# First attention of a four-block kernel: another order for maxima, projections and scores, and a third buffer of exponentials

## The chip, the cores and the metric

One Trainium2 chip, all eight cores, each running the same program on one launch. The metric is the time of the slowest core in microseconds: a median of 1877.56 us over three runs (1875.61 to 1880.27). TensorE (PE) multiplies matrices, VectorE (DVE), ScalarE (ACT) and GpSimd (POOL) do the rest, SyncE (SP) issues the DMAs; the engines run on their own and meet at semaphores only.

## The reference

Four blocks over `x` of 4 x 1024 x 128, each of the form x + layernorm(block(layernorm(x))). The change is in the first alone:

```
q, k, v = x @ wq.T, x @ wk.T, x @ wv.T      # 16 heads of 64
q, k    = rope(q), rope(k)
scores  = q @ k.T * 64 ** -0.5, causal, 1024 x 1024 a head
out     = softmax(scores) @ v, heads joined, @ wo.T
```

Then follow a gated feed-forward block (384 hidden), a second attention (16 heads of 8, not causal) and a block of attention over the batch with eight experts, of which each core computes its own 128 rows.

## The kernel before

Every core computes the first attention for all rows. Its unit is a pair of heads: `ALL` = 4 batches x 8 pairs = 32 pairs, g = 0 to 31. The two heads lie in partitions 0 to 63 and 64 to 127, and the products of queries and keys for both run as 64-row tiles of the array next to each other. Scores stand transposed, keys by queries: key tile kt (0 to 7, 128 keys) by chunk c of 512 queries, twelve `UNITS` a pair, since the causal mask empties c = 0 from kt = 4 on. Work on a pair goes through these steps:

- `project` (L429): four products of 512 columns into the two banks of `ms`, queries (j = 0, 1) and keys (2, 3); VectorE's `turn` (L1302) reads each bank, multiplies by cosines and sines, shuffles, adds (the rope), into `qs` and `ks`.
- The operands are split in a high part of the matmul's short format and a rest: `high_part` (ScalarE, L890), `query_low_parts` (VectorE, L1337), `key_low_parts` (GpSimd, L1116), into QH, QL, KH, KL, two buffers each (u = g % 2).
- Maxima: nine `max_visit`s (L448) a pair multiply high parts only, rows as queries, into `ms`, and VectorE's `maxima` (L1343) reduces each over the keys; `ms_pair` is both banks, so a visit waits until VectorE has read the one ahead. The maxima are transposed by TensorE (`maxima`, L469), negated by ScalarE (L902) and laid as one row by SP (`max_rows`, L319).
- `scores` (L474): three products of parts and a fourth that adds the row of maxima, into `st`, two banks per chunk c; then the mask by two small products. ScalarE's `exponentials` (L923) turn them into `p0`, two buffers by kt % 2.
- `weigh` (L502): values times exponentials, into `av`. GpSimd's `add_keys` (L1122) adds the exponentials over the key tiles, `sum_keys` (L521) over the partitions; SP lays the sums as rows, VectorE inverts them, SP spreads the inverses, `scale_out` (L1371) multiplies.
- `project_out` (L531) runs in two halves in the pairs g % 8 = 1 and 2 of the next batch, VectorE's `attention_out` (L1378) reads it a pair later; in g % 8 = 4 and 5 the next batch's tokens are normalised and transposed.

Nothing reorders this: on each engine the order is that of the loop over pairs, written out by hand. TensorE's `pair(g)` (L545) steps through kt: scores of kt + 1, weighing of kt, and in between, by the tables of L69 to L76, the visits of pair g + 1 in steps 1 to 5, the values of g + 1 in step 4, its turned maxima in step 5, the projections of g + 2 in steps 5 to 7, the sum of keys at the end. Before tile kt is overwritten in `p0`, tile kt - 2 must be weighed and added:

```
gone, tile = divmod(TILES * g + kt - 2, TILES)
...
    act.wait_ge(added, (TILES - 1) * gone + max(tile, 1))
```

`take(k)` (L392) makes the next user of bank k of `ms` wait for the reader of the last one.

## Time and profile before

| | |
|---|---|
| runs, median (lowest to highest) | 1877.56 us (1875.61 to 1880.27) |
| the profiled execution's own time | 1882.89 us |
| its span, slowest core (core 0) | 1881.1 us, granted clock 0.916 |
| the other cores | 1862.2 to 1874.2 us, 0.918 to 0.929 |
| busy: PE, DVE, ACT, POOL | 81%, 57%, 34%, 40% |
| chain that ended last, by engine | PE 48%, DVE 25%, POOL 11%, issue 8%, ACT 6% |
| HBM over the span | 18 GB/s |

The page's rows say, for a line of the program, how long its instructions ran and what released them. Durations of matmuls are pipelined: two starts behind each other tell what one costs better than its own length. The granted clock is TensorE's, 1.00 for 2.4 GHz and 0.50 for 1.2 GHz; a number in between is a mixture over the stretch. Busy time is a sum over stages, so the stretch of the first attention is read by itself.

### The profile page before, as it was taken

The page shows a single profiled execution, that of the slowest core. Times are in us where ns is not written, and L with a number is a line of the kernel's source. Part 1 is how long each engine was busy: PE and PEld are TensorE (multiplying, and loading weights), DVE is VectorE, ACT ScalarE, POOL GpSimd, SP SyncE. Part 2 cuts the span into 40 slices and gives each one's busy share as a digit, 9 for nine tenths or more (in the row PEclk, how much of TensorE's full clock was granted, in tenths as well). Part 3 has the DMA queues.
Part 4 walks back from the last instruction along what each step waited for, and adds up shares of the span by engine and source line. Part 5 has one row for each costly group of instructions (what it writes and reads, how often), then busy time and mean ns, then how long its engine had stood idle before and what let it go on. Part 6 is the DMA issues. An engine that isn't in the chain of part 4 may idle for free.

```text
span 1881.1 us, 28512 instructions; the slowest of 8 cores (1862.2 to 1881.1 us)
## 1 busy us (share of the span) xinstructions
PE 1524.0 (81%) x11208; PEld 862.3 (46%) x11208; DVE 1080.4 (57%) x1954; ACT 637.6 (34%) x886; POOL 755.7 (40%) x396
## 2 busy tenths in 40 slices
PE   4888888888888888888888888888887867889577
PEld 2444444444554444455444445454445543455245
DVE  5555565566556665555665665556534786755432
ACT  1343333333223433322333333323331223566322
POOL 1445454444444445544454444444561343432000
PEclk7899899999889999999899999889998987899878
DMA  3000000000000000000000000000010300000000
GB/s 93 5 17 20 17 17 17 18 24 22 17 6 23 22 20 17 17 17 17 17 17 18 21 24 20 14 17 18 16 36 12 125 1 1 1 1 2 1 1 6
DMA packets 19972, 36.41 MB, mean 19 GB/s; under 512 B 3904, under 2 KB 13824, under 8 KB 19456
## 3 DMA queue, kind: packets, MB, share of 16 engines
q1 hardware_dynamic: 19840, 34.59, 6.4%
q8 instruction: 90, 1.47, 0.3%
q14 instruction: 42, 0.34, 0.1%
HBM read 33.50 MB, written 0.52 MB: 18 GB/s over the span
## 4 chain that ended last, share of the span: by engine, by line
PE 48%; DVE 25%; POOL 11%; issue 8%; ACT 6%; DMA 1%; DVEq 0%; ACTq 0%; POOLq 0%
DVE mx L1355 13%; PE st L491 9%; PE ms L435 8%; POOL area L1129 7%; PE ms L456 6%; PE av L513 4%; PE ms L443 3%; PE ms L540 3%; ACT area L935 3%; DVE area L1277 2%; DVE area L1252 2%; PE ms L720 2%; PE st L829 2%; DVE extra L1325 2%; POOL rstd L1114 2%
## 5 line engine op out<-in xcount | busy, mean ns | idle before, releaser
L1355 DVE TENSOR_REDUCE mx<-ms 128x2 f32<-128x1024 f32 (+1 forms) x376 | 351.7, 956 | 444.3 <-PE ms L464 245.0
L1135 POOL TENSOR_TENSOR area<-area 128x1536 f32<-128x1536 f32 (+2 forms) x192 | 402.2, 2095 | 380.6 <-ACT area L935 371.0
L935 ACT ACTIVATE area<-st 128x1024 f32<-128x1024 f32 (+3 forms) x384 | 305.5, 808 | 661.9 <-PE st L497 403.9
L491 PE MATMUL st<-parts 64*128 64x512 f32 (+3 forms) x2304 | 314.3, 376 | 70.5 <-ACT area L935 68.8
L513 PE MATMUL av<-area 128*64 128x512 f32 (+3 forms) x1536 | 322.5, 529 | 0.4 <-ACT area L935 0.4
L491 PEld LDWEIGHTS st<-parts 64*128 64x128 f32 x2304 | 187.2, 190 | 205.2 <-issue 106.1
L456 PE MATMUL ms<-parts 64*128 64x512 f32 (+1 forms) x752 | 160.6, 431 | 101.3 <-DVE mx L1355 73.1
L1252 DVE TENSOR_TENSOR extra<-ms,area 128x1024 f32<-128x1024 f32 x128 | 155.1, 1221 | 85.1 <-PE ms L435 84.6
L1114 POOL TENSOR_TENSOR rstd<-var,neghalf 128x8 f32<-128x8 f32 (+3 forms) x34 | 49.7, 1463 | 380.2 <-DVE var L1269 380.1
L435 PE MATMUL ms<-xT,w 128*128 128x512 f32 x256 | 176.0, 803 | 2.4 <-ACT xT L886 1.7
L456 PEld LDWEIGHTS ms<-parts 64*128 64x128 f32 x752 | 82.8, 195 | 204.3 <-DVE mx L1355 157.9
L491 PE MATMUL st<-parts,ones_row 64*128 64x512 f32 (+3 forms) x768 | 138.5, 350 | 0.0
L513 PEld LDWEIGHTS av<-area 128*64 128x64 f32 x1536 | 89.2, 142 | 103.2 <-issue 83.8
L1129 POOL TENSOR_TENSOR area<-area 128x1792 f32<-128x1792 f32 x32 | 127.6, 3989 | 0.0
L1128 POOL COPY area<-area 128x256 f32<-128x256 f32 x32 | 20.5, 641 | 240.8 <-ACT area L935 240.8
L886 ACT ACTIVATE area<-ms 128x512 f32<-128x512 f32 (+1 forms) x100 | 59.4, 595 | 163.7 <-PE ms L443 103.3
L1542 DVE TENSOR_REDUCE mx<-ms 128x1 f32<-128x512 f32 x128 | 85.4, 688 | 34.7 <-PE ms L720 33.9
L1325 DVE STREAM_SHUFFLE extra<-extra 128x512 f32<-128x512 f32 x128 | 88.4, 740 | 0.0
L1120 POOL TENSOR_TENSOR parts<-area,parts 128x1024 fp32r<-128x1024 f32 x32 | 75.9, 2371 | 17.5 <-ACT parts L886 17.5
L1252 DVE TENSOR_TENSOR area<-extra 128x512 f32<-128x512 f32 x128 | 81.8, 682 | 0.0
L443 PEld LDWEIGHTS ms<-w,xT 128*128 128x128 f32 x512 | 60.2, 193 | 46.8 <-issue 46.7
L443 PE MATMUL ms<-w,xT 128*128 128x128 f32 x512 | 65.6, 282 | 19.5 <-DVE mx L1355 17.0
(170 smaller groups left out, 2009.4 us busy)
## 6 DMA issues: line engine op xcount, KB each, us to landing
area<-inverse SPq DMA_DIRECT2D x64, 256.0 KB, 3.9
area<-wmoe SPq DMA_DIRECT2D x8, 514.0 KB, 12.2
w<-wl SPq DMA_DIRECT2D x32, 128.0 KB, 2.1
w<-wl SPq DMA_DIRECT2D x32, 64.0 KB, 1.8
sum_rows<-area SPq DMA_DIRECT2D x128, 2.0 KB
area<-late SPq DMA_DIRECT2D x1, 1622.5 KB, 8.5
x_all<-x_in SPq DMA_DIRECT2D x1, 1536.0 KB, 14.8
area<-rope SPq DMA_DIRECT2D x1, 1024.0 KB, 10.8
```

The costliest lines, as they stand in the source:

```text
L435: nc.tensor.matmul(take(j % 2), w0[:, kind, :], xT[:, batch_of(g) % 2, c * CH:(c + 1) * CH], start=True, stop=True).then_inc(full_dve, 1)
L443: mm = nc.tensor.matmul(to[:, i * P:(i + 1) * P], xT[:, batch_of(g) % 2, (4 * k + i) * P:(4 * k + i + 1) * P], w0[:, 2, :], start=True, st ...
L456: last[h] = nc.tensor.matmul(to[:, h, off:off + width], QH[u][r, i * P:(i + 1) * P], KH[u][r, c * CH:c * CH + width], start=True, stop=True)
L491: last[h] = nc.tensor.matmul(st_pair[c][:, h, a - c * CH:CH], k[r], q[r, a:z], start=(n == 0), stop=(n == 3))
L513: mm = nc.tensor.matmul(av[h * C0:(h + 1) * C0, a:z], v0[:, g % 2, kt, h * C0:(h + 1) * C0], p0[:, kt % 2, h, a:z], start=(kt == 0), stop= ...
L935: nc.scalar.activation(p0[:, kt % 2, :, a:z], st_pair[c][:, :, a - c * CH:CH], ACT.Exp, scale=SCALE0).then_inc(exps, 1)
L1114: nc.gpsimd.tensor_tensor(rstd[:, 0:n], var[:, 0:n], neghalf[:].broadcast_to([P, n]), ALU.pow).then_inc(rstd_ready, 1)
L1129: done = nc.gpsimd.tensor_tensor(psum_keys[:, :, P:T], p0[:, 0, :, P:T], p0[:, 1, :, P:T], ALU.add)
L1135: done = nc.gpsimd.tensor_tensor(psum_keys[:, :, cols], psum_keys[:, :, cols], p0[:, kt % 2, :, cols], ALU.add)
L1252: return nc.vector.tensor_tensor(dst, a, b, op)
L1325: nc.vector.stream_shuffle(turned[:, j % 2, 1], turned[:, j % 2, 1], SWAP).then_inc(dve_own, own.up())
L1355: last = nc.vector.tensor_reduce(columns[:, c, :, k], source[:, :, off:off + width], AX.X, ALU.max)
```

## The change

- Chunk c = 1 comes ahead of c = 0 in `UNITS`.
- `p0` has three buffers (`SPARE`), its third beside the operands; a tile waits for the one three back.
- QH, QL, KH, KL have three buffers (u = g % 3), the maxima two.
- Of pair g + 2, visits 0 to 4 run in steps 4 to 6 of pair g; of pair g + 1, visits 5 to 8 in steps 0 to 3. Visits 0, 1 and 3 go to the first half of `st` (`ON_SCORES`), the others to `ms`.
- The first scores of pair g + 1 stand at the head of step 7. Queries of pair g + 3 are projected at the end of pair g, keys of g + 2 in steps 0 and 1; the values of g + 1 ahead of the weighing of step 4, the turned maxima behind it; the sum of keys of g - 1 in step 0.
- ScalarE, GpSimd, VectorE and SP follow: high parts and low parts of g + 2, the rope in six pieces between the maxima, `scale_out(g - 1)`, the weights of g + 3.
- Ahead of the first pair, five visits of pair 1 and the queries of pair 2 are added.

```diff
-UNITS = [(kt, c) for kt in range(TILES) for c in range(kt // 4, CHUNKS)]
+
+UNITS = [(kt, c) for kt in range(TILES) for c in ((1, 0) if kt < 4 else (1,))]
...
-VISITS_IN_STEP = {1: (0, 0, 1), 2: (1, 0, 1), 3: (1, 0, 1), 4: (1, 0, 1), 5: (1, 0, 1)}
-TURN_MAXIMA, VALUES_AT = 5, 4
+EARLY_VISITS = 5
+VISITS_BEFORE = {4: (0,), 5: (1,), 6: (3,)}
+VISITS_BEHIND = {0: (5,), 1: (6,), 2: (7,), 3: (8,), 5: (2,), 6: (4,)}
+
+ON_SCORES = (0, 1, 3)
+VALUES_AT, TURN_MAXIMA, TURN_X = 4, 4, 2
...
-PROJECT_IN_STEP = {5: (0, 2), 6: (2, 3), 7: (3, 4)}
-HIGH_AFTER = {(0, 1): 0, (1, 0): 1}
-HIGH_PARTS = 2
+KEYS_IN_STEP = {0: 2, 1: 3}
+SPARE = 3
...
+        mxs = sb("mxs", [P, 2, 2, 2 * TILES])
+        mx = mxs[:, 0]
...
+        with ExitStack() as first:
+            ops0 = first.enter_context(nc.sbuf_tensor("ops0", [P, 14, T], F32R))
+            p_more = first.enter_context(nc.sbuf_tensor("p_more", [P, 2, 2, T], F32))
         parts = sb("parts", [P, 16, T], F32R)
...
+        QH, QL, KH, KL = ([ops0[:, 3 * n + u, :] for u in range(3)] for n in range(4))
+        MR = [ops0[:, 12 + u, :] for u in range(2)]
...
+        p_area = cut(4096, 4 * T).rearrange("p (b h t) -> p b h t", b=2, h=2)
+        p0 = [p_area[:, 0], p_area[:, 1], p_more[:, 0]]
...
-            for g in range(-1, ALL):
+            sp.wait_ge(rope_done, 2 * CHUNKS)
+            load_wqk0(1)
+            sp.wait_ge(values_ready, 2)
+            load_wv0(1)
+            max_rows(0)
+            sp.wait_ge(rope_done, 2 * 2 * CHUNKS)
+            load_wqk0(2)
+            for g in range(ALL):
                 if g > 0:
                     sums_to_rows(g - 1)
+                if g + 3 < ALL:
+                    sp.wait_ge(rope_done, 2 * CHUNKS * (g + 3))
+                    load_wqk0(g + 3)
+                if g > 0:
+                    spread_inverses(g - 1)
                 if g + 2 < ALL:
-                    sp.wait_ge(rope_done, 2 * CHUNKS * (g + 2))
-                    load_wqk0(g + 2)
                     sp.wait_ge(values_ready, 2 * (g + 2))
                     load_wv0(g + 2)
                 if g + 1 < ALL:
                     max_rows(g + 1)
-                if g > 0:
-                    spread_inverses(g - 1)
...
+                if n in ON_SCORES:
+                    before = [m for m in ON_SCORES if m < n]
+                    if before:
+                        pe.wait_ge(max_free, visits_before(g, before[-1]) + 1)
+                    elif g > 1:
+                        pe.wait_ge(exps, PER_PAIR * (g - 2) + unit(3, 0) + 1)
+                    else:
+                        pe.wait_ge(first_free, len(VISITS))
+                    return st_pair[0]
+                for k in range(2):
+                    take(k, by=(max_free, visits_before(g, n) + 1))
+                return ms_pair
...
                 last = [None, None]
-                if kt == 0 and c == 0:
-                    pe.wait_ge(hi_done, HIGH_PARTS * (g + 1))
+                if kt == 0 and c == 1:
+                    pe.wait_ge(hi_done, 2 * (g + 1))
                     pe.wait_ge(qlo_done, g + 1)
                     pe.wait_ge(klo_done, g + 1)
...
+                if kt == 0 and c == 0 and g + 1 < ALL:
+                    pe.wait_ge(max_free, visits_before(g + 1, ON_SCORES[-1]) + 1)
+                products = [(KH[u][:, cols], QH[u]), (KH[u][:, cols], QL[u]), (KL[u][:, cols], QH[u]), (ones_row[:], MR[g % 2])]
...
-                to = take(0, by=(sums_ready, g + 1))
+                to = take(1, by=(sums_ready, g + 1))
...
             def pair(g):
-                coming, further, visit = g + 1 < ALL, g + 2 < ALL, 0
                 for kt in range(TILES):
-
-                    for place, number in enumerate(VISITS_IN_STEP.get(kt, (0, 0, 0)) if coming else (0, 0, 0)):
-                        for _ in range(number):
-                            max_visit(g + 1, visit)
-                            visit += 1
-                        if place < 2:
-                            if kt + 1 < TILES and (kt + 1, place) in UNITS:
-                                scores(g, kt + 1, place)
-                            elif kt + 1 == TILES and coming:
-                                scores(g + 1, 0, place)
+                    if kt == TILES - 1 and g + 1 < ALL:
+                        for c in (1, 0):
+                            scores(g + 1, 0, c)
+                    visits(g + 2, VISITS_BEFORE.get(kt, ()))
+                    if kt + 1 < TILES:
+                        for c in ((1, 0) if kt + 1 < 4 else (1,)):
+                            scores(g, kt + 1, c)
+                    for n in VISITS_BEHIND.get(kt, ()):
+                        visits(g + (1 if n >= EARLY_VISITS else 2), (n,))
+                    if kt == VALUES_AT and g + 1 < ALL:
+                        values(g + 1)
                     for c in range(kt // 4, CHUNKS):
                         weigh(g, kt, c)
-                    if kt == VALUES_AT and coming:
-                        values(g + 1)
-                    if kt == TURN_MAXIMA and coming:
+                    if kt == 0 and g > 0:
+                        sum_keys(g - 1)
+                    if kt in KEYS_IN_STEP and g + 2 < ALL:
+                        project(g + 2, KEYS_IN_STEP[kt])
+                    if kt == TURN_X and g % PAIRS == PAIRS - 3 and batch_of(g) + 1 < B:
+                        transposed_x(batch_of(g) + 1)
+                    if kt == TURN_MAXIMA and g + 1 < ALL:
                         maxima(g + 1)
-                    if kt == TURN_MAXIMA and g % PAIRS == PAIRS - 3 and batch_of(g) + 1 < B:
-                        transposed_x(batch_of(g) + 1)
-                    if further:
-                        for j in range(*PROJECT_IN_STEP.get(kt, (0, 0))):
-                            project(g + 2, j)
-                sum_keys(g)
+                if g + 3 < ALL:
+                    for j in range(CHUNKS):
+                        project(g + 3, j)
                 if g > PAIRS and g % PAIRS in (1, 2):
                     project_out(batch_of(g) - 1, g % PAIRS - 1)
...
+            visits(1, range(EARLY_VISITS))
+            for j in range(CHUNKS):
+                project(2, j)
             pe.wait_ge(ops_prepared, 1)
-            for c in range(CHUNKS):
+            for c in (1, 0):
                 scores(0, 0, c)
...
+            sum_keys(ALL - 1)
...
-                gone, tile = divmod(TILES * g + kt - 2, TILES)
+                gone, tile = divmod(TILES * g + kt - SPARE, TILES)
...
                 for kt, c in UNITS:
                     exponentials(g, kt, c)
-                    if (kt, c) == (0, 1) and g > 0:
+                    if (kt, c) == (0, 0) and g > 0:
                         drain_av(g - 1, 1)
+                    if (kt, c) == (1, 0) and g > 0:
                         drain_sums(g - 1)
-                    if coming and (kt, c) in HIGH_AFTER:
-                        high_part(g + 1, HIGH_AFTER[kt, c])
-                    if (kt, c) == (VALUES_AT + 1, 1) and coming:
+                    if (kt, c) == (1, 0) and g + 2 < ALL:
+                        high_part(g + 2, 0)
+                    if (kt, c) == (3, 0) and g % PAIRS == PAIRS - 3 and batch_of(g) + 1 < B:
+                        drain_x(batch_of(g) + 1)
+                    if (kt, c) == (3, 0) and g + 2 < ALL:
+                        high_part(g + 2, 1)
+                    if (kt, c) == (4, 1):
+                        drain_av(g, 0)
+                    if (kt, c) == (VALUES_AT + 1, 1) and g + 1 < ALL:
                         values(g + 1)
-                    if (kt, c) == (TURN_MAXIMA + 1, 1) and coming:
                         minus_maxima(g + 1)
-                    if (kt, c) == (TURN_MAXIMA + 1, 1) and g % PAIRS == PAIRS - 3 and batch_of(g) + 1 < B:
-                        drain_x(batch_of(g) + 1)
-                drain_av(g, 0)
...
+            for n in range(2):
+                high_part(1, n)
...
+                pool.wait_ge(exps, PER_PAIR * g + unit(kt, 0 if kt < 4 else 1) + 1)
+                this, before = (p0[(TILES * g + k) % SPARE] for k in (kt, kt - 1))
...
-                    if kt == 1 and (g > PAIRS and g % PAIRS in (2, 3) or g % PAIRS == PAIRS - 4 and batch_of(g) + 1 < B):
+                    if kt == 2 and (g > PAIRS and g % PAIRS in (2, 3) or g % PAIRS == PAIRS - 4 and batch_of(g) + 1 < B):
 
                         inverse_roots()
-                    if kt == 3 and g + 1 < ALL:
-                        key_low_parts(g + 1)
+                    if kt == 5 and g + 2 < ALL:
+                        key_low_parts(g + 2)
                     add_keys(g, kt)
...
                 def add(j):
+
+                    if g > 0 and j == 0:
+                        dve.wait_ge(hi_done, 2 * g - 1)
+                        dve.wait_ge(qlo_done, g)
+                    if g > 0 and j == CHUNKS:
+                        dve.wait_ge(hi_done, 2 * g)
+                        dve.wait_ge(klo_done, g)
...
+            def visits(g, *numbers):
+
+                if g >= ALL:
+                    return
+                columns = mxs[:, g % 2].rearrange("p c (h i) -> p c h i", h=2)
+                for n in numbers:
+                    source = (st_pair[0] if n in ON_SCORES else ms_pair) if g > 0 else first_pairs[n % len(first_pairs)]
+                    if n == 0 and g > 1:
+                        dve.wait_ge(rows_ready, g - 1)
                     for h in range(2):
                         dve.wait_ge(max_full[h], len(VISITS) * g + n + 1)
-                    for i, c, width in tiles:
...
+                if numbers[-1] == len(VISITS) - 1:
+                    dve.wait_ge(*((max_free, len(VISITS) * g) if g > 0 else (first_free, len(VISITS))))
+                    both = [columns[:, c, :, a:a + 4] for c, a in ((0, 4), (1, 0))]
+                    tt(both[0], both[0], both[1], ALU.max).then_inc(mx_ready, 1)
...
-            turn(1)
+            visits(0, *range(len(VISITS)))
+            turn(1, *TURN_ORDER)
+            query_low_parts(1)
+            visits(1, *range(EARLY_VISITS))
+            turn(2, (0, 0), (0, 1))
             dve.wait_ge(x_loaded, DMAS)
             for g in range(ALL):
                 half_out = g > PAIRS and g % PAIRS in (2, 3)
                 next_tokens = g % PAIRS == PAIRS - 4 and batch_of(g) + 1 < B
+                turn(g + 2, (1, 0), (2, 0))
                 if half_out:
                     attention_out(g % PAIRS - 2)
                 if next_tokens:
                     moments(TILES, lambda i: x_all[:, (batch_of(g) + 1) * TILES + i, :])
-                if g >= 2:
-                    scale_out(g - 2)
-                if g + 1 < ALL:
-                    query_low_parts(g + 1)
-                    maxima(g + 1)
+                visits(g + 1, 5)
+                turn(g + 2, (1, 1), (2, 1), (0, 2), (1, 2), (2, 2))
+                visits(g + 1, 6)
+                turn(g + 2, (0, 3), (1, 3), (2, 3))
+                visits(g + 1, 7)
                 if g > 0:
                     invert_sums(g - 1)
+                visits(g + 1, 8)
+                visits(g + 2, 0)
+                if g + 2 < ALL:
+                    query_low_parts(g + 2)
+                visits(g + 2, 1, 2, 3, 4)
+                if g > 0:
+                    scale_out(g - 1)
+                turn(g + 3, (0, 0), (0, 1))
                 if half_out:
                     add_attention(batch_of(g) - 1, g % PAIRS - 2)
                 if next_tokens:
                     batch_tokens(batch_of(g) + 1, known=True)
-                if g + 2 < ALL:
-                    turn(g + 2)
-            scale_out(ALL - 2)
```

## Rows read from the trace of the kernel before

**Rows 1.** Stretch; its us; busy PE, PEld, DVE, ACT, POOL; PEclk; DMA share; GB/s.

```profile
50.30:1415.00 1364.70, 1148.45 (x8800) 630.69 (x8799) 787.89 (x1182) 460.71 (x641) 637.52 (x296) 0.94 0.07 18
1415.00:1881.10 466.10, 350.77 (x2312) 218.92 (x2312) 261.33 (x711) 171.16 (x237) 111.16 (x88) 0.87 0.04 15
```

**Rows 2.** TensorE's waits from 100 to 1400: us in total, times, longest us.

```profile
PE ms L456 <- DVE mx L1355: 70.7, 124, 1.1
PE st L491 <- ACT area L935: 63.9, 69, 3.5
PE ms L456 <- ACT area L886: 23.3, 30, 0.8
PE ms L472 <- DVE mx L1252: 22.6, 30, 1.0
```

**Rows 3.** ScalarE's waits for GpSimd in the same stretch.

```profile
ACT area L935 <- POOL area L1129: 157.5, 31, 7.7
ACT area L935 <- POOL area L1135: 51.9, 16, 3.5
```

**Rows 4.** GpSimd's copy, once a pair: min/median/max ns, first and last start us.

```profile
L1128 POOL COPY area<-area x32: 391/462/1492, 58.5 to 1392.5; 128x256 f32<-128x256 f32 x32
```

**Rows 5.** The view of rows 1: two single pairs, two parts of another pair.

```profile
142.40:181.40 39.00, 32.50 (x267) 17.71 (x267) 24.23 (x33) 14.38 (x20) 19.27 (x10) 1.00 0.08 21
702.60:743.30 40.70, 34.19 (x265) 18.11 (x265) 24.21 (x33) 14.39 (x20) 19.21 (x9) 0.96 0.06 18
645.50:650.70 5.20, 5.03 (x19) 2.97 (x21) 1.81 (x3) 1.46 (x3) 0.00 (x0) 0.67 0.03 10
650.70:661.10 10.40, 10.40 (x78) 4.64 (x76) 9.73 (x17) 6.57 (x10) 0.73 (x1) 1.00 0.18 49
```

**Rows 6.** TensorE's timeline, two pairs: start us, us, instruction and count, idle before.

```profile
469.59 7.38 PE L540 MATMUL ms<-cst,area 128*128 128x128 f32 x64 [0.81 <-ACT area L886]
...
655.23 1.13 PE L435 MATMUL ms<-xT,w 128*128 128x512 f32 x2
656.29 1.06 PE L527 MATMUL ms<-area,ones 128*32 128x512 f32 x8
657.28 0.79 PE L491 MATMUL st<-parts 64*128 64x384 f32 x6
658.16 0.94 PE L491 MATMUL st<-parts 64*128 64x512 f32 x6
659.25 1.94 PE L513 MATMUL av<-area 128*64 128x512 f32 x8
```

**Rows 7.** VectorE's timeline in the same two pairs.

```profile
477.01 0.89 DVE L1263 BATCH_NORM_STATS2 stats<-ms 128x6 f32<-128x128 f32 x4 [5.51 <-PE ms L540]
...
479.69 1.22 DVE L1252 TENSOR_TENSOR area<-area 128x1024 f32<-128x1024 f32 x1
...
634.28 1.23 DVE L1355 TENSOR_REDUCE mx<-ms 128x2 f32<-128x1024 f32 x1 [0.86 <-PE ms L464]
...
652.05 0.72 DVE L1325 STREAM_SHUFFLE extra<-extra 128x512 f32<-128x512 f32 x1
...
653.32 1.28 DVE L1252 TENSOR_TENSOR area<-extra 128x512 f32<-128x512 f32 x2
654.51 1.22 DVE L1252 TENSOR_TENSOR extra<-ms,area 128x1024 f32<-128x1024 f32 x1
```

**Rows 8.** Two DMAs' issue in SP's timeline; a 64 KB load's us to landing (page).

```profile
646.27 1.39 SPq L326 DMA_DIRECT2D parts<-mrows  x2
...
w<-wl SPq DMA_DIRECT2D x32, 64.0 KB, 1.8
```

**Rows 9.** The timeline: VectorE's rope of pair 1, GpSimd's additions in pair 31.

```profile
55.17 1.27 DVE L1252 TENSOR_TENSOR area<-extra 128x512 f32<-128x512 f32 x2
...
1398.61 14.38 POOL L1135 TENSOR_TENSOR area<-area 128x1536 f32<-128x1536 f32 x6 [1.70 <-ACT area L935]
```

**Rows 10.** The view of rows 1, a stretch behind the first attention.

```profile
1500.00:1600.00 100.00, 69.04 (x258) 40.69 (x256) 75.38 (x209) 31.55 (x53) 38.55 (x31) 0.82 0.00 1
```

More of the change, by code:

```diff
@@ L160, in block_program @@
         bias_high = sb("bias_high", [P, 2 * GROUPS])
+        with ExitStack() as first:
+            ops0 = first.enter_context(nc.sbuf_tensor("ops0", [P, 14, T], F32R))
+            p_more = first.enter_context(nc.sbuf_tensor("p_more", [P, 2, 2, T], F32))
         parts = sb("parts", [P, 16, T], F32R)
-        QH, QL, KH, KL, MR = ([parts[:, 2 * n + u, :] for u in range(2)] for n in range(5))
+        QH, QL, KH, KL = ([ops0[:, 3 * n + u, :] for u in range(3)] for n in range(4))
+        MR = [ops0[:, 12 + u, :] for u in range(2)]
         head_rows = [slice(0, 64), slice(64, P)]
@@ L513, in weigh @@
                     mm = nc.tensor.matmul(av[h * C0:(h + 1) * C0, a:z], v0[:, g % 2, kt, h * C0:(h + 1) * C0],
-                                          p0[:, kt % 2, h, a:z], start=(kt == 0), stop=last, skip_group_check=True)
+                                          p0[(TILES * g + kt) % SPARE][:, h, a:z], start=(kt == 0), stop=last, skip_group_check=True)
                 if last:
@@ L890, in high_part @@
             def high_part(g, n):
-                u = g % 2
                 act.wait_ge(rope_done, CHUNKS * (2 * g + n + 1))
-                copy((QH, KH)[n][u], (qs, ks)[n]).then_inc(hi_done, 1)
+                copy((QH, KH)[n][g % 3], (qs, ks)[n]).then_inc(hi_done, 1)
             def values(g):
@@ L911, in drain_sums @@
                     act.wait_ge(sums_loaded, 4 * DMAS * g)
-                copy(sums, bank[0]).then_inc(sums_ready, 1)
+                copy(sums, bank[1]).then_inc(sums_ready, 1)
             def drain_x(b):
@@ L1127, in add_keys @@
                         pool.wait_ge(sums_ready, g)
-                    nc.gpsimd.tensor_copy(psum_keys[:, :, 0:P], p0[:, 0, :, 0:P]).then_inc(pool_own, own.up())
-                    done = nc.gpsimd.tensor_tensor(psum_keys[:, :, P:T], p0[:, 0, :, P:T], p0[:, 1, :, P:T], ALU.add)
+                    nc.gpsimd.tensor_copy(psum_keys[:, :, 0:P], before[:, :, 0:P]).then_inc(pool_own, own.up())
+                    done = nc.gpsimd.tensor_tensor(psum_keys[:, :, P:T], before[:, :, P:T], this[:, :, P:T], ALU.add)
                 else:
@@ L1134, in add_keys @@
                     cols = slice(kt * P, T)
-                    done = nc.gpsimd.tensor_tensor(psum_keys[:, :, cols], psum_keys[:, :, cols], p0[:, kt % 2, :, cols],
+                    done = nc.gpsimd.tensor_tensor(psum_keys[:, :, cols], psum_keys[:, :, cols], this[:, :, cols],
                                                    ALU.add)
@@ L1331, in add @@
                     tt(to[:, c * CH:(c + 1) * CH], turned[:, j % 2, 0], turned[:, j % 2, 1], ALU.add).then_inc(rope_done, 1)
-                for step, j in TURN_ORDER:
-                    (multiply, shuffle, add)[step](j)
+                if g < ALL:
+                    for step, j in stages:
+                        (multiply, shuffle, add)[step](j)
             def query_low_parts(g):
-                u = g % 2
-                dve.wait_ge(hi_done, HIGH_PARTS * g + 1)
-                dve.wait_ge(rope_done, 2 * CHUNKS * (g + 1))
+                u = g % 3
+                dve.wait_ge(hi_done, 2 * g + 1)
                 tt(QL[u], qs, QH[u].bitcast(F32), ALU.subtract).then_inc(qlo_done, 1)
-            def maxima(g):
-                if g > 0:
-                    dve.wait_ge(rows_ready, g)
-                columns = mx[:].rearrange("p c (h i) -> p c h i", h=2)
-                for n, tiles in enumerate(VISITS):
-                    source, off = ms_pair if g > 0 else first_pairs[n % len(first_pairs)], 0
+            def visits(g, *numbers):
+                if g >= ALL:
+                    return
+                columns = mxs[:, g % 2].rearrange("p c (h i) -> p c h i", h=2)
+                for n in numbers:
+                    source = (st_pair[0] if n in ON_SCORES else ms_pair) if g > 0 else first_pairs[n % len(first_pairs)]
+                    if n == 0 and g > 1:
+                        dve.wait_ge(rows_ready, g - 1)
                     for h in range(2):
                         dve.wait_ge(max_full[h], len(VISITS) * g + n + 1)
-                    for i, c, width in tiles:
+                    off = 0
+                    for i, c, width in VISITS[n]:
                         k = i % 4 if c else i
@@ L1404, in _ @@
             dve.wait_ge(consts_done, 3)
-            turn(0)
+            turn(0, *TURN_ORDER)
             query_low_parts(0)
-            maxima(0)
-            turn(1)
+            visits(0, *range(len(VISITS)))
[3 more added lines that the diff above has]
+            turn(2, (0, 0), (0, 1))
             dve.wait_ge(x_loaded, DMAS)
```

70 lines of the change are left out of this document (29 added, 41 removed).

## The prediction

> **What bounds the kernel now.** I read the stretches by stage first. The first attention runs from 50.3 to 1415.0 us of a span of 1881.1 and takes 1364.7 us; TensorE is busy for 1148.45 us of that, VectorE for 787.89, GpSimd for 637.52, ScalarE for 460.71 [rows 1]. So TensorE is the fullest engine and still idle for 216 us, at a mean granted clock of 0.94, a mixture of its two levels, 1.2 and 2.4 GHz. Then the waits by engine: nearly all of what TensorE waits for is four things in turn, VectorE reading a maxima visit out of `ms` (70.7 us), ScalarE's exponentials (63.9), ScalarE emptying `ms` after the values (23.3) and the transposed maxima waiting for VectorE's last maximum (22.6) [rows 2]. The exponentials are late because ScalarE itself waits for GpSimd: 157.5 us in 31 waits for the addition at L1129, one in each pair and 5.1 us each, and 51.9 us for the later additions [rows 3]; with two buffers, the tile kt overwrites kt - 2, which GpSimd must have added.
>
> Then single pairs. GpSimd's copy at L1128 runs once a pair, at 58.5 us in pair 0 and 1392.5 in pair 31 [rows 4]: 1334.0 us for 31 pairs, 43.0 each. An ordinary pair takes 40.7 us at a clock of 0.96, and one that kept the upper level throughout 39.0 us, of which TensorE is busy 32.50, VectorE 24.23, ScalarE 14.38, GpSimd 19.27 [rows 5]. So 31 ordinary pairs are 1261.7 us, and the other 72 us lie in the pairs that also carry the output projection (six halves of 7.38 us, 44 us, [rows 6]) or the next batch's tokens (28 us).
>
> The clock is part of the price. In one pair the records show 0.67 over 5.2 us, right behind the visits that wait for VectorE one after another, and 1.00 over the next 10.4 us, in which TensorE was busy without a break [rows 5]. So here the low level follows idleness.
>
> **The change part by part.** The instructions on TensorE, VectorE, ScalarE and GpSimd are the same in kind and number. What changes is order and three extra buffers (exponentials, operands, maxima), so the sum for a pair is TensorE's 32.50 us plus whatever waits are left. I walked a pair from its row durations, with time 0 where the scores (1, 1) start, and about 0.15 us for each handover. TensorE's steps 0 to 7 come to 6.3, 5.2, 3.8, 3.1, 4.7, 2.4, 2.0 and 4.7 us (from start to start in a pair's timeline; shapes not among [rows 6] by their width); they add up to 32.2, against the 32.50 measured as busy.
>
> *Exponentials in three buffers.* Tile 3 now waits for the addition that frees tile 0. The scores (1, 1) and (1, 0) take 1.09 and 0.88 us [rows 6], so the last exponential of tile 1 is done at about 3.1; copy and L1129 last to about 7.6. The exponentials of tile 3 have their scores only at about 12.6. The 5.1 us wait goes, with 5 us to spare. GpSimd's 19.27 us then lie under a pair of 33; its last addition ends near 28, and the sum of keys that needs it has moved to 4.2 us into the next pair.
>
> *Visits to two buffers, two pairs ahead.* Visits 0, 1 and 3 go to the first half of `st`, free once the exponentials of tile 3 are done, the rest to `ms`. In ms the chain is now: visit 5, sum of keys and first key projection, visit 6, second key projection, visit 7, visit 8, values, turned maxima, visit 2, visit 4, two query projections. Each needs the reader of the one ahead. A reduce takes 1.23, a rope multiply 1.22, a shuffle 0.72, two additions 1.28, [rows 7]; a projection 1.13, the sum of keys 1.06, the first two weighings 1.94 [rows 6]. The tight places: VectorE has read visit 5 at 4.1, and the sum of keys wants the bank at 4.2; visit 6 wants both banks at 8.1, freed at 7.8; its reduce ends at 10.4 and the projection behind it is due at 10.4; visit 7 wants its bank at 13.2, freed at 13.0; visit 4 at 26.5, freed at 26.3. Everywhere else there is over half a microsecond. That is a chain with little spare but none missing. I charge 0.3 us a pair; the bounds are 0 and the 4 us that would remain if VectorE, idle for only 33 - 24 us of the new pair, were late by 0.4 us at each of ten handovers (half of the 180.5 us of rows 2 is 2.9 a pair).
>
> *Projections and rope spread.* Queries of pair g + 3 stand at a pair's end, keys of g + 2 in steps 0 and 1. Their cover is TensorE's weighing; where that is short, the visit behind stalls by the multiply, 1.2 us, which is inside the 4 us bound.
>
> *The maxima rows.* They leave ScalarE at about 23.6; the two DMAs of SP take 1.39 us to issue, and a transfer of 64 KB lands in 1.8 us [rows 8], so the rows are there at about 27; the product that needs them starts at 28.3. Ahead of them SP now has the next pair's weights (waits for the rope, about 14.4), the inverses' store and spread (about 16.5 to 20) and the values' weight (22.5): all earlier, and the sums' rows at about 6.2, whose readers wait until 15. If rows were late by 1 us, TensorE would lose 31 us over the kernel.
>
> *VectorE's special pairs.* Reading the output projection (2.68 us from its statistics to the next operation, [rows 7]) and the next batch's moments now stand ahead of visit 5, which the sum of keys needs. The room there is about 1.3 us, so six halves pay 7.4 + 1.4 us; with the other 28 us left as they are, special pairs cost 72 + 8 = 80 us. Nothing excludes that they gain as the ordinary pairs do; from below I take 60.
>
> *Ends.* Pairs 29 and 30 lack work of later pairs: two projections, then four and five visits, about 9 us less on TensorE. Ahead of the first scores now stand pair 1's high parts, five visits and pair 2's queries: pair 1's rope ends at 56.4 [rows 9]; a copy, five visits of about 1.5 us each on two buffers and two projections end near 67.5, against 50.3 before, + 17 us. The last pair's additions, 14.38 us in one run behind tile 2 [rows 9], stay, but start without the stall: - 3 us.
>
> *The clock.* At 2.4 GHz throughout, a pair is 32.5. If the special pairs each have one low stretch, as in the row of 0.67, they pay some 1.5 us each, 12 pairs, + 18 us.
>
> **Sum**, against the profiled execution's own 1882.9 us: 31 x (32.5 + 0.3) + 80 - 9 + 18 = 1106 us between the first and the last mark, where there were 1334, so - 228; + 17 - 3 at the ends; 1669 us. That execution is 5.3 us above the median 1877.6, so the forecast is **1664 us**. With the bounds low (no waits, special pairs 60, no low stretch): 31 x 32.5 + 60 - 9 = 1059, - 275 + 14, 1617 in the median's terms. As a check from the other side: if only the 216 us of idleness went and the clock stayed at 0.94, it would be 1878 - 216 + 17 = 1679.
>
> **Rivals.**
> (a) *The waits move and half of them stay.* For: the tight places above hang together, VectorE would be 74% full, and one late reduce is passed to the next user of `ms`. Against: 9 us of VectorE's pair are still free. With 4 us a pair for 0.3: 31 x 3.7 = 115 us more, **1779 us**.
> (b) *A denser TensorE gets a lower clock.* A pair is then 32.5 / c. What speaks for it: 1500 to 1600 us ran at 0.82 [rows 10]; against: that stretch is only 69% busy, so its low clock goes with idleness, and the 10.4 us without a break stood at 1.00. At 0.82: 31 x (32.5 / 0.82 + 0.3) + 88 - 9 = 1317, - 17 + 14: **1875 us**, no change. The Trainium skill speaks for this rival (TensorE: Matmul & The Clock Gate, section "Seeing it yourself"): "on the default power profile budget 1.95 GHz, not 2.4 GHz, for sustained all-core dense matmul". By that, an estimate from the page, a pair would be 32.5 x 2.4 / 1.95 = 40.0 us. This trace, with eight cores at work, shows no such level in the first attention, but no sustained stretch as dense as the new one either.
> (c) *The other side: the clock below that.* Same place, and the point from which it decides is where 31 x 32.5 / c takes back the 228 - 14 us and the 18 us already charged: 32.5 / c = 32.5 + 232 / 31 = 40.0, c = 0.81; at 0.75 a pair is 43.6 and the total 31 x 43.6 + 97 - 9 = 1440, + 106 + 14: **1998 us**. For it speaks only that no row shows the new density for long; 0.75 would need half of the time at 1.2 GHz.
> (d) *The overlap isn't had at all*: a wait in the new order that I misread (the exponentials of tile 3 for `st`, the weights behind the rope on SP) holds each pair near 39 us: 31 x 39 + 89 = 1298, - 36 + 14, about 1856 us.
>
> **How the numbers follow.** Forecast (1617 to 1715): 0.60. (a), 1715 to 1830: 0.24. (b) 0.06, (c) 0.04, (d) 0.04; below 1617: 0.02. A measurement of this kernel tells apart about 0.3% (5.6 us). Faster: 0.60 + 0.24 + 0.02 + 0.03 of (d) + 0.02 of (b) = 0.91; same: 0.02 of (b) and 0.01 of (d), 0.03; slower: (c) and 0.02 of (b), 0.06. The range from 1605 to 1810 leaves out the top of (a) (0.04), (b) to (d) (0.14), and 0.01 below.
>
> **What would show it.** Marks of GpSimd's copy about 33 us apart in ordinary pairs; no wait of ScalarE for L1129; TensorE's waits for VectorE's maxima under 20 us in the same 1300 us (93.3 in the two rows of before); a clock of 0.98 or more in ordinary pairs, TensorE over 95% busy there; first scores near 67 us. Wrong are the steps if marks stand 36 to 37 us apart with waits at visits 6, 7 or 4 (rival a), if they stand 39 to 40 apart with TensorE busy throughout at about 0.8 (b), or if the wait before the ones-row product exceeds 1 us (the maxima rows).

## The result, and the profile after

The changed kernel takes 1689.8 us (four runs, 1687.8 to 1691.9) where the kernel before took 1878.1: a ratio of 0.900, 95% interval 0.898 to 0.901. The forecast was 1664, the range 1605 to 1810. Runs in which one die ran at a lower clock are left out of all comparisons here; of the kernel `e6` below only two of five remain, so it has no interval.

The page of the kernel after, its first lines and the chain of waits (engine, busy us, share of the span):

```profile
span 1690.0 us, 28478 instructions; the slowest of 8 cores (1675.0 to 1690.0 us)
...
PE 1446.6 (86%) x11208; PEld 849.9 (50%) x11208; DVE 1213.9 (72%) x1954; ACT 638.0 (38%) x886; POOL 786.9 (47%) x396
...
PE 64%; DVE 21%; issue 8%; POOL 3%; ACT 2%; DMA 1%; DVEq 0%; POOLq 0%; ACTq 0%
```

TensorE's share is up, as it should be. But VectorE, which was busy for 57% of 1881 us, about 1080, is busy for 1214 now, with the same operations on the same data. That is the first sign of what the prediction lacked.

The view of rows 1 and 5, kernel after: from GpSimd's first copy to its last (31 pairs), two ordinary pairs, and six microseconds inside the first of these.

```profile
75.18:1203.62 1128.44, 1040.76 (x8605) 603.53 (x8603) 896.41 (x1140) 447.45 (x624) 648.51 (x287) 0.97 0.08 21
588.95:623.80 34.85, 32.74 (x266) 18.66 (x265) 28.53 (x32) 14.27 (x21) 20.46 (x9) 0.95 0.08 23
658.70:692.03 33.33, 31.20 (x266) 17.40 (x265) 28.48 (x32) 14.53 (x21) 20.48 (x9) 1.00 0.09 24
594.00:600.00 6.00, 4.74 (x34) 3.43 (x34) 3.84 (x7) 1.60 (x3) 3.51 (x2) 0.72 0.00 0
```

31 pairs take 1128 us (1334 before [rows 4]; forecast 1106). An ordinary pair, timed from one copy to the next, takes 34.85 us or 33.3: seven and four of eleven on this core, about half each over all cores. TensorE is busy for 31.2 us of that at the upper level; VectorE for 28.5, where it was 24.2 [rows 5].

TensorE's waits from 100 to 1200 us (us in total, times, longest), kernel after:

```profile
PE ms L468 <- DVE mxs L1408: 55.1, 29, 2.0
PE ms L562 <- DVE mxs L1408: 18.4, 7, 3.8
PE ms L489 <- DVE y L1434: 5.2, 6, 1.2
PE ms L575 <- DVE extra L1302: 3.0, 6, 0.6
```

The four waits of [rows 2] are gone. One is new and stands once in each pair, 1.9 us long: the second key projection (L468) waits until VectorE has reduced visit 6 (L1408). It is one of the places that the prediction had called tight. The second row, the sum of keys (L562) waiting for visit 5, stands in seven pairs only, those with the next batch's tokens or right behind an output projection. Why is VectorE late for visit 6? Its timeline, then GpSimd's and TensorE's, in one pair (start us, us, instruction):

```profile
585.25 0.69 DVE L1302 TENSOR_TENSOR area<-extra 128x512 f32<-128x512 f32 x1
...
591.53 2.48 DVE L1302 TENSOR_TENSOR area<-extra 128x512 f32<-128x512 f32 x1
593.93 1.28 DVE L1408 TENSOR_REDUCE mxs<-ms 128x2 f32<-128x768 f32 x2
...
604.85 1.59 DVE L1302 TENSOR_TENSOR mxs<-mxs 128x8 f32<-128x8 f32 x1
```

```profile
589.43 4.02 POOL L1178 TENSOR_TENSOR area<-area,p_more 128x1792 f32<-128x1792 f32 x1
593.60 3.70 POOL L1184 TENSOR_TENSOR area<-area 128x1536 f32<-128x1536 f32 x1
...
604.04 2.38 POOL L1184 TENSOR_TENSOR area<-area,p_more 128x1024 f32<-128x1024 f32 x1 [1.32 <-ACT p_more L979]
```

```profile
595.26 1.12 PE L468 MATMUL ms<-xT,w 128*128 128x512 f32 x2 [1.99 <-DVE mxs L1408]
```

The rope's addition takes 0.69 us at 585.25, with GpSimd idle, and 2.48 us at 591.53, beside GpSimd's addition, which runs to 589.43 + 4.02 = 593.45; the VectorE addition ends at 594.01. A maximum over eight columns takes 1.59 us and ends with GpSimd's addition, at 606.42. So an operation of VectorE with both inputs in SBUF stands still until GpSimd's running addition is done; below, this is called the lock. The traces bear it out closely: of the 116 rope additions from 100 to 1200 us, the 78 that start while GpSimd is idle take 0.69 us, and the 38 that start beside an addition of GpSimd all end 0.55 us behind that addition, however long it still had to run. Not every operation of GpSimd does this: beside its powers over 128x8 (1.64 us, in e1 below) the rope's addition keeps 0.68 us. All operations of a kind, grouped by form, kernel before (first three, 100 to 1200 us) and after (last three; us in total, mean ns):

```profile
L1252 DVE TENSOR_TENSOR area<-extra 128x512 f32<-128x512 f32 x100 | 63.9, 682 | 0.0
L1252 DVE TENSOR_TENSOR parts<-area,parts 128x1024 fp32r<-128x1024 f32 x26 | 31.8, 1222 | 0.1
L1252 DVE TENSOR_TENSOR mx<-mx 128x8 f32<-128x8 f32 x25 | 4.2, 167 | 0.8
```

```profile
L1302 DVE TENSOR_TENSOR area<-extra 128x512 f32<-128x512 f32 x116 | 133.2, 1149 | 9.7
L1302 DVE TENSOR_TENSOR ops<-area,ops 128x1024 fp32r<-128x1024 f32 x29 | 67.2, 2317 | 0.0
L1302 DVE TENSOR_TENSOR mxs<-mxs 128x8 f32<-128x8 f32 x30 | 47.3, 1577 | 1.0
```

Multiplications with one input in PSUM stay at 1222 ns, reductions and shuffles keep their times. Before, the rope's additions and the small maxima ran while GpSimd was idle, and the subtraction met only its copy and its powers over 128x8; the new order puts all three beside its additions. The kernel before has the lock too, the other way around: in six of its pairs GpSimd's copy, 0.39 to 0.47 us in the others, comes upon VectorE's subtraction and takes 1.48 or 1.49. The 1492 ns of [rows 4] are one of these; the prediction took from that row only when the copies start.

```profile
480.83 1.22 DVE L1252 TENSOR_TENSOR parts<-area,parts 128x1024 fp32r<-128x1024 f32 x1
```

```profile
480.82 1.48 POOL L1128 COPY area<-area 128x256 f32<-128x256 f32 x1 [0.48 <-ACT area L935]
```

So these engines do not meet at semaphores only, as the description ahead of the prediction has it. The Trainium skill has the rule ("SBUF — State Buffer", section "Who interferes with whom"): a VectorE instruction with two SBUF inputs contends with a GpSimd instruction that reads SBUF, through a port pair that the two share and that one of them locks for itself. The trace agrees (2.48 us for 0.69).

### The profile page after: what moved, and what is told of

Its sections match the earlier page's. It is cut to its first block, busy times and chain, and to the rows that moved or that the text cites. A ratio compares the mean times of both kernels' runs of the same rounds, so it can differ in the third digit from the quotient of the medians.

```text
span 1690.0 us, 28478 instructions; the slowest of 8 cores (1675.0 to 1690.0 us)
## 1 busy us (share of the span) xinstructions
PE 1446.6 (86%) x11208; PEld 849.9 (50%) x11208; DVE 1213.9 (72%) x1954; ACT 638.0 (38%) x886; POOL 786.9 (47%) x396
## 4 chain that ended last, share of the span: by engine, by line
PE 64%; DVE 21%; issue 8%; POOL 3%; ACT 2%; DMA 1%; DVEq 0%; POOLq 0%; ACTq 0%
PE st L526 15%; PE av L548 12%; PE ms L468 7%; DVE mxs L1408 5%; DVE extra L1302 3%; PE ms L489 3%; PE ms L476 3%; PE ms L575 3%; PE st L489 2%; DVE area L1327 2%; DVE extra L1370 2%; PE ms L562 2%; PE ms L765 2%; DVE stats L1313 2%; PE st L874 2%
## 5 line engine op out<-in xcount | busy, mean ns | idle before, releaser
L979 ACT ACTIVATE area<-st 128x1024 f32<-128x1024 f32 (+3 forms) x256 | 200.9, 811 | 370.6 <-PE st L526 252.3
L1184 POOL TENSOR_TENSOR area<-area 128x1280 f32<-128x1280 f32 (+2 forms) x128 | 293.0, 2289 | 65.4 <-ACT area L979 56.3
L526 PE MATMUL st<-ops 64*128 64x512 f32 (+3 forms) x2304 | 306.9, 373 | 0.3
L1408 DVE TENSOR_REDUCE mxs<-ms 128x2 f32<-128x1024 f32 (+3 forms) x283 | 236.3, 862 | 68.5 <-PE ms L497 66.5
L526 PEld LDWEIGHTS st<-ops 64*128 64x128 f32 x2304 | 203.4, 196 | 140.4 <-issue 107.6
L1302 DVE TENSOR_TENSOR extra<-ms,area 128x1024 f32<-128x1024 f32 x128 | 153.9, 1222 | 127.2 <-PE ms L468 127.0
L548 PE MATMUL av<-area 128*64 128x512 f32 (+3 forms) x1024 | 204.3, 506 | 1.7 <-ACT area L979 1.7
L468 PE MATMUL ms<-xT,w 128*128 128x512 f32 x256 | 146.9, 681 | 59.3 <-DVE mxs L1408 56.9
L1184 POOL TENSOR_TENSOR area<-area,p_more 128x1536 f32<-128x1536 f32 (+2 forms) x64 | 146.8, 2293 | 35.4 <-ACT p_more L979 31.1
L1302 DVE TENSOR_TENSOR area<-extra 128x512 f32<-128x512 f32 x128 | 143.9, 1127 | 10.1
L526 PE MATMUL st<-ops,ones_row 64*128 64x512 f32 (+3 forms) x768 | 139.1, 357 | 0.0
L489 PE MATMUL ms<-ops 64*128 64x512 f32 (+1 forms) x566 | 114.7, 418 | 11.0 <-DVE y L1434 5.2
L1408 DVE TENSOR_REDUCE mxs<-st 128x2 f32<-128x1024 f32 (+2 forms) x101 | 120.0, 1192 | 2.1 <-PE st L497 1.2
L468 PEld LDWEIGHTS ms<-xT,w 128*128 128x128 f32 x256 | 43.1, 198 | 139.5 <-DVE mxs L1408 82.7
```

The source lines that it names most:

```text
L468: nc.tensor.matmul(take(j % 2), w0[:, kind, :], xT[:, batch_of(g) % 2, c * CH:(c + 1) * CH], start=True, stop=True).then_inc(full_dve, 1)
L489: last[h] = nc.tensor.matmul(to[:, h, off:off + width], QH[u][r, i * P:(i + 1) * P], KH[u][r, c * CH:c * CH + width], start=True, stop=True)
L526: last[h] = nc.tensor.matmul(st_pair[c][:, h, a - c * CH:CH], k[r], q[r, a:z], start=(n == 0), stop=(n == 3))
L548: mm = nc.tensor.matmul(av[h * C0:(h + 1) * C0, a:z], v0[:, g % 2, kt, h * C0:(h + 1) * C0], p0[(TILES * g + kt) % SPARE][:, h, a:z], star ...
L979: nc.scalar.activation(p0[(TILES * g + kt) % SPARE][:, :, a:z], st_pair[c][:, :, a - c * CH:CH], ACT.Exp, scale=SCALE0).then_inc(exps, 1)
L1184: done = nc.gpsimd.tensor_tensor(psum_keys[:, :, cols], psum_keys[:, :, cols], this[:, :, cols], ALU.add)
```

## The experiments: the missing 2 us

The theory is that this lock makes the wait at L468. Its rivals: VectorE is simply late in its order, or everything on it runs slower beside GpSimd.

**e1: visit 6 ahead of the addition (2, 2).**

```diff
-                turn(g + 2, (1, 1), (2, 1), (0, 2), (1, 2), (2, 2))
+                turn(g + 2, (1, 1), (2, 1), (0, 2), (1, 2))
                 visits(g + 1, 6)
-                turn(g + 2, (0, 3), (1, 3), (2, 3))
+                turn(g + 2, (2, 2), (0, 3), (1, 3), (2, 3))
```

> The changed kernel with one edit on VectorE: visit 6 is reduced ahead of the first addition of the keys' rope, not behind it. Theory A (lock): an operation of VectorE with both inputs in SBUF waits until GpSimd's running addition has ended; that makes this addition 2.48 us for 0.69, holds visit 6's reduction and with it TensorE's second key projection by 2.0 us a pair, and the pause is followed by a stretch at 1.2 GHz in most pairs (34.85 us for 33.27). Then the projection's wait goes below 0.3 us, an ordinary pair takes 31.3 to 32.0 us, the total is 1600 to 1625. Theory B (chain): the users of ms follow each other too closely, so that the projection waits for visit 6's reduction wherever the addition stands: 1 us or more of the wait stays and the total is 1670 to 1690. The addition itself stays above 1 us long in both if GpSimd still runs beside it.

Measured: 1648.9 us, 0.876 of before (0.873 to 0.879). An ordinary pair takes 31.60 us, 3.25 less, and TensorE no longer waits at L468. So the 2.0 us wait and the low-clock stretch that follows it in the longer pairs (0.72 in the row from 594 to 600) go together: 2.0 us, and 34.85 - 33.27 = 1.6 us for the clock. The total misses the 1600 to 1625 expected. The lock moved to other places, which e8 below tests; VectorE, then GpSimd, in pair 5, which also transposes the next batch's tokens:

```profile
252.29 3.68 DVE L1302 TENSOR_TENSOR area<-extra 128x512 f32<-128x512 f32 x1
```

```profile
251.96 3.46 POOL L1184 TENSOR_TENSOR area<-area 128x1536 f32<-128x1536 f32 x1
```

Started 0.33 us after GpSimd's, the addition waits out nearly all of it. Pairs with the next batch's tokens, and those behind an output projection, take 34 to 39 us.

**e2: GpSimd's first addition in four pieces, order unchanged.**

```diff
-                    done = nc.gpsimd.tensor_tensor(psum_keys[:, :, P:T], before[:, :, P:T], this[:, :, P:T], ALU.add)
+                    for n in range(4):
+                        cols = slice(P + n * (T - P) // 4, P + (n + 1) * (T - P) // 4)
+                        done = nc.gpsimd.tensor_tensor(psum_keys[:, :, cols], before[:, :, cols], this[:, :, cols], ALU.add)
```

> The changed kernel with GpSimd's largest addition (128x1792, 4.0 us) done in four of 128x448, nothing else. Theory A (lock until the running instruction ends): VectorE's addition waits for the rest of one piece of about 1.1 us, so it takes 0.7 to 1.8 us for 2.48, the projection's wait falls from 2.0 to 0.3 to 1.3 us, the total to 1620 to 1670. Theory C (both are slowed while they run together, as with a shared bandwidth): the addition stays near 2.5 us and the total near 1690, whatever the size of GpSimd's pieces.

Measured: 1657.5 us, 0.881 (0.879 to 0.883); an ordinary pair takes 32.21. VectorE's addition, then GpSimd's four:

```profile
605.16 0.72 DVE L1304 TENSOR_TENSOR area<-extra 128x512 f32<-128x512 f32 x1
```

```profile
603.06 4.88 POOL L1180 TENSOR_TENSOR area<-area 128x448 f32<-128x448 f32 x4
```

The same addition in the same place, beside the same work of GpSimd, takes 0.72 us. The order is as it was, so a late VectorE is not the reason; and a general slowing beside GpSimd is not, as it would have stayed. What counts is how long GpSimd's one running instruction still has to go. GpSimd pays 0.86 us for its pieces. TensorE's waits from 100 to 1200 us show why the pair isn't shorter still:

```profile
PE ms L489 <- DVE mxs L1410: 17.1, 25, 1.8
PE ms L468 <- DVE mxs L1410: 6.3, 26, 0.5
```

The wait at L468 falls from 55.1 to 6.3 us. But VectorE's next key addition now falls beside GpSimd's next one, which is whole (1.78 us in place of 0.69), and visit 7 behind it comes late.

**e5: everything with two SBUF inputs behind the visits.** Beyond e1, visit 7 goes ahead of the last key addition, and the queries' low parts go behind visits 1 to 4.

```diff
                 visits(g + 1, 6)
-                turn(g + 2, (2, 2), (0, 3), (1, 3), (2, 3))
+                turn(g + 2, (2, 2), (0, 3), (1, 3))
                 visits(g + 1, 7)
+                turn(g + 2, (2, 3))
...
+                visits(g + 2, 1, 2, 3, 4)
                 if g + 2 < ALL:
                     query_low_parts(g + 2)
-                visits(g + 2, 1, 2, 3, 4)
```

> The changed kernel with each maximum that TensorE waits for reduced ahead of the two-input operations of VectorE: visit 6 ahead of the first key addition (as in the run before), visit 7 ahead of the second, the query's low parts behind visits 1 to 4. Theory A: ordinary pairs stay at 31.6 us, the waits that were left in the pairs behind the special ones (10.7 us of TensorE waiting for maxima) go, 1620 to 1643. Rival: the later second addition makes the keys' high parts and with them visit 0 late; TensorE then waits for visit 0, 0.5 us a pair or more, 1650 to 1680.

Measured: 1666.3 us, 0.885 (0.882 to 0.888), worse than e1, as the rival had it; ordinary pairs take 33.05 or 34.65 us for 31.60. The keys' rope is late now, ScalarE waits for it, and TensorE's visit 0 for ScalarE's high parts:

```profile
PE st L489 <- ACT ops L931: 20.4, 19, 1.1
...
ACT ops L931 <- DVE area L1302: 98.7, 29, 4.1
```

Moving an operation out of the lock costs whoever needs its result.

**e6: the order of e5, all additions of GpSimd in pieces of at most 128 x 2 x 256.**

```diff
+            def split(a):
+                n = -((a - T) // 256)
+                return [slice(a + (T - a) * k // n, a + (T - a) * (k + 1) // n) for k in range(n)]
...
+                    for cols in split(P):
...
+                    for cols in split(kt * P):
```

> The same with all of GpSimd's additions in pieces of at most 128x2x256. Theory A: no two-input operation of VectorE waits for more than one piece, about 1.3 us; each further piece costs GpSimd some 0.3 us, 8 to 10 more of them a pair, which its 11 free microseconds hold: 1610 to 1640, at least 5 us under the run without pieces if VectorE's lock waits still set the time there, the same if not.

Measured: 1620.6 and 1624.4 us; an ordinary pair takes 31.20, and the wait for ScalarE's high parts is gone.

**e8: the order of e1 with the pieces of e6.**

> This is the order of the run with visit 6 ahead of the key addition (2, 2) alone, with all GpSimd additions in pieces of at most 128 x 2 x 256. Two theories. Lock theory: a VectorE addition with both inputs in SBUF waits for at most one piece, about 0.7 us, instead of up to 4.0, and nothing has to be moved behind the later visits; then an ordinary pair is 31.2 us (31.60 with whole additions in this order, 31.20 with pieces and everything moved), no wait of TensorE for visit 0 remains, the pairs behind the special ones stay under 35 us (34 to 39 with whole additions), and the total is 1605 to 1625 us, 0.855 to 0.866 of before. Rival: what the order with everything moved gained over visit 6 alone lay in the order, not in the pieces; then pairs stay at 31.6, those behind special ones at 34 to 39, and the total stays at 1640 to 1650. GpSimd's own pieces cost some 1 us more a pair for the first addition (4.88 for 4.02) in both; if GpSimd were late by that, ScalarE's waits for it would exceed 60 us from 100 to 1200.

Measured: 1611.5 us, 0.857 of before (0.854 to 0.860), the fastest kernel here. From 100 to 1200 us, the small maximum as grouped above, then the largest of TensorE's waits; last the view of rows 5 for one ordinary pair and for 1000 us (the 1000 us hold a stretch at a lower clock, told of at the end):

```profile
L1307 DVE TENSOR_TENSOR mxs<-mxs 128x8 f32<-128x8 f32 x30 | 21.9, 730 | 1.0
```

```profile
PE ms L562 <- DVE mxs L1413: 17.5, 7, 3.8
```

```profile
584.56:615.74 31.18, 31.06 (x266) 17.40 (x265) 26.35 (x32) 14.44 (x21) 23.04 (x18) 1.00 0.10 26
...
100.00:1100.00 1000.00, 969.75 (x8009) 558.15 (x8008) 796.77 (x1099) 417.50 (x580) 663.50 (x525) 0.96 0.08 22
```

The lock is shorter, not gone: the small maximum takes 730 ns, between 167 alone and 1577 beside whole additions. TensorE is busy for 31.06 of 31.18 us. ScalarE's waits for GpSimd, which the expectation set at 60 us for a GpSimd that is late, come to 31. That pairs behind special ones stay under 35 us was missed by a little (up to 36.2 outside that stretch, with up to 39.1 in e1). The largest wait left is that of the sum of keys for visit 5, seven times and 17.5 us.

## The experiments: which part carries the gain

**e4: no visits in `st`, all nine in `ms`.**

```diff
-ON_SCORES = (0, 1, 3)
+ON_SCORES = ()
```

> The changed kernel with all visits in ms, none on the scores' banks. If the second place for visits is what takes TensorE's wait for VectorE's maxima away, visits 0 to 4 wait for each other again, 3 to 4 us a pair: 1780 to 1820. If starting them two pairs ahead is enough, under 1 us a pair: 1690 to 1720.

Measured: 1890.5 us (one run), beyond both ranges expected: the whole gain is lost. An ordinary pair takes 40.82 us. TensorE's waits from 100 to 1200:

```profile
PE ms L489 <- DVE mxs L1408: 70.4, 103, 1.0
PE ms L468 <- DVE mxs L1408: 42.2, 25, 2.0
PE ms L476 <- DVE mxs L1408: 38.0, 26, 1.6
```

The first and the third row, 108 us, are visits and values waiting for `ms`, as in the kernel before [rows 2]; the second is the wait at L468 that the changed kernel has too. In this order one pair of banks does not pass nine visits and four projections in 33 us; three visits taken off it are worth 40.82 - 34.85 = 6.0 us a pair, the lower clock behind the waits (0.92 in most ordinary pairs) included.

**e3: two buffers of exponentials in the new order** (`SPARE = 2`).

> The changed kernel with two buffers of exponentials again. If the third buffer carries the gain, the wait of 5.1 us a pair of before comes back and with it 2 to 5 us a pair: 1750 to 1850. If the new order makes it needless (tile 2's exponentials have some 9 us until they are weighed, tile 3's scores come late anyway), 0 to 1 us a pair: 1690 to 1720.

Measured: 1697.3 us (one run), 7.5 above the three buffers; from GpSimd's first copy to its last it is 2 us (1127 for 1125, medians of the eight cores), so most of the 7.5 lies outside this stage. ScalarE's wait for GpSimd is back, and TensorE is hardly touched:

```profile
ACT area L979 <- POOL area L1178: 111.2, 30, 4.6
...
PE st L526 <- ACT area L979: 2.4, 1, 2.4
```

**e7: the old order with three buffers of exponentials**, the third in free space, the tile's index (8 g + kt) % 3 in ScalarE, TensorE and GpSimd.

```diff
-                gone, tile = divmod(TILES * g + kt - 2, TILES)
+                gone, tile = divmod(TILES * g + kt - 3, TILES)
```

> The kernel before with three buffers of exponentials and nothing else. If TensorE's wait for exponentials (63.9 us) was only GpSimd's addition behind the second buffer, it goes, and with it part of the low-clock stretches: 1780 to 1815. If what comes behind (the maxima visits that wait for each other in ms) takes its place: 1845 to 1880.

Measured: 1773.9 us (one run), lower than expected; an ordinary pair takes about 37. TensorE's waits from 100 to 1200:

```profile
PE ms L460 <- DVE mx L1360: 64.8, 113, 1.1
...
PE st L495 <- ACT area L939: 3.4, 16, 0.3
PE st L495 <- ACT p_more L939: 1.5, 7, 0.3
```

The wait for exponentials, 55.1 us in this stretch of the kernel before, falls to 4.9, the waits for maxima stay. So the buffer is worth 104 us in the old order (1878.1 - 1773.9) and at most 7.5 in the new one, which with two buffers alone is worth 181 (1878.1 - 1697.3): the two parts overlap, and their gains don't add up. The 104 us are more than the wait of 63.9 [rows 2] that went; the granted clock from 100 to 1200 us rose with it, from 0.94 to 0.97. And with all visits in `ms` the old order (1773.9) beats the new one (1890.5, e4): the new order pays only with the second place for visits.

## Why the prediction came out as it did

Against its own sum of 1669 for a profiled execution, the profiled one after took 1691.9, 23 us more. Step by step:

- **A pair at 32.5 + 0.3: the residual waits were mis-sized.** This is the failed term: 0.3 us stood for what measures 3.6, that is 2.0 of wait and 1.6 of low clock behind it in the pairs of 34.85. The place was right (the projection behind visit 6, whose reduce was to end when it was due). The price was not: "two additions 1.28" came from a row where GpSimd was idle [rows 7], and I never laid VectorE's walk beside GpSimd's. The lock adds 1.8 us right ahead of visit 6. The bounds of 0 to 4 us held it, but they were drawn for another cause (ten handovers late by 0.4 us each).
- **TensorE's own 32.5** came out at 31.2, at the same count of instructions and the same clock (31.06 in e8). At 1.00 throughout, the busy time goes with the number of pauses: 32.5 us with eleven pauses of over 0.05 us (before), 32.3 with eight (e7), 31.1 with two (after) and 31.1 with one (e8). So the 32.5 seems to hold something of each pause; no run shows how much.
- These two together: 34.85 for 32.8, over the 29 pairs that are not at the end 29 x 2.05 = + 59 us.
- **Special pairs and low clock, 80 + 18**: 61 us above 34.85 each, - 37. The six halves of the output projection cost 53 us, as forecast (6 x 8.8); the next batch's tokens and the low stretches, 28 + 18 in the sum, come to 9. Low stretches stand behind the 2 us wait of ordinary pairs too, not only in the special ones.
- **End pairs**: the last two take 31.16 and 25.11 us, 56.3, where 2 x 32.8 - 9 = 56.6 was forecast.
- Together 59 - 37 = + 22 us, nearly the whole difference. Errors of both signs stood in the sum (+ 97 for the waits, - 38 for the 32.5, - 37 for the special pairs), and the nearness of 1664 is in good part luck.
- **The ends held**: first scores at 68.8 us (forecast 67.5), the first copy 16.7 us later (17), the stretch behind the last one 486.4 for 488.6 us (- 2.2; forecast - 3).
- **The exponentials' wait goes**: it did, one wait of ScalarE for L1178 (L1129 before) is left, of 2.5 us. But e3 shows that the new order takes it off TensorE's path also without the third buffer; the reason given was half of the story.
- **The maxima rows** came in time; no wait before the ones-row product.
- **Rival (a)**, half of the waits stay, was right in kind and not in size: 3.6 us a pair stayed where it had 4, but in one place and by a cause that it didn't name, and other terms took back most of the difference. **(b) and (c)**, a lower clock for a denser TensorE, did not decide here: the pair at 658.70 stood at 1.00, and e8 holds 1.00 with TensorE busy for 31.06 of 31.18 us (but see below). **(d)** did not come.
- Of the signs listed, the waits for maxima (74 us in place of under 20), the density (31.2 of 33.3 us, 94%) and the clock (0.95 in the pairs of 34.85) missed. The lock accounts for the density, the clock and 55 of the 74 us; the other 18 are the sum of keys behind visit 5 in special pairs, which stay in e8.

## What to carry to other kernels

When an operation of VectorE is moved, price it with what GpSimd does at its new place: with both inputs in SBUF it can last as long as GpSimd's instruction. Moving one such operation out of the way (e1) and cutting GpSimd's additions into pieces together did best (e8); moving more operations (e5) cost whoever needed their results. Two cures for one stall are not worth their sum; try each alone, in the old order and the new. A buffer that many steps share sets the pace as a chain: in the new order, taking three users off it was worth the whole gain (1890.5 to 1689.8 us).

## What the hardware showed

A granted clock of 0.81, between the two levels, exists too, on some cores at some times. In the profiled execution of e8, cores 7 and 5 of the same die, in the same 110 us:

```profile
762.32:872.97 110.65, 109.12 (x805) 59.95 (x803) 82.12 (x104) 44.54 (x63) 67.42 (x55) 0.82 0.08 22
```

```profile
762.32:872.97 110.65, 107.52 (x937) 61.28 (x934) 91.17 (x122) 50.61 (x71) 82.28 (x66) 1.00 0.10 26
```

Cores 6 and 7 stand at 0.81 from about 770 to 929 us, in each single stretch of 5 us within, with TensorE busy for 157 of the 158.5 us; pairs take 36 to 37.5 us there, where core 1 needs 31.2 to 34.3, and the first attention lasts some 20 us longer on these two cores. The other six cores do the same work at 0.97 to 1.00. Between GpSimd's first copy and its last this is the only such stretch in the traces. Behind that, the level is common: in the profiled execution of each of e1 to e8 two, four or six cores stand at 0.81 for 100 to 135 us in all, always in neighbouring pairs (0 and 1, 2 and 3, and so on), and in those of the kernels before and after none does. Core 0 of e1, where core 2 has 0.97 in the same stretch:

```profile
1378.40:1448.30 69.90, 67.39 (x548) 39.61 (x540) 39.34 (x66) 42.21 (x55) 23.16 (x19) 0.81 0.00 1
```

The Trainium skill ("TensorE: Matmul & The Clock Gate", section "Seeing it yourself") describes a limiter that takes a whole die to 13/16 (81%) while three cores of it run dense matmuls. The level agrees; the extent doesn't: in most of these executions two of a die's four cores, while the other two, about as busy (65.44 of the same 69.90 us on core 2 of e1), do not. Why these cores, and why then, stays open.
